# Row constants of a folded attention: products on ScalarE, adds on GpSimd, in a new order round the second norm

**Trace summary.** One profiled execution on the slowest core, in us unless ns is written; L12 is line 12 of the kernel. 1 busy time (PEld: TensorE's weight loads), 2 busy tenths in 40 slices (PEclk: granted clock), 3 DMA queues, 4 the chain that ended last, 5 costly groups with the idle time before them and its releaser, 6 DMA issues. The chain is left out here.

```text
span 170.9 us, 3032 instructions; the slowest of 8 cores (167.5 to 170.9 us)
## 1 busy us (share of the span) xinstructions
PE 155.3 (91%) x1145; PEld 122.6 (72%) x1145; DVE 107.0 (63%) x209; ACT 80.2 (47%) x146; POOL 82.7 (48%) x97
## 2 busy tenths in 40 slices
PE   6489899999999969999988799979989999988993
PEld 2246697979797737779877479859977665556992
DVE  0023838666784786699897897566988774116841
ACT  3011614434252240252657779924986767153620
POOL 4002394868982399549989495043996000010000
PEclk9858999999999996999999999999999999999999
DMA  2999999999999208989500000000000000000001
GB/s 25 292 320 345 314 367 326 341 327 339 292 321 317 116 0 276 278 241 342 219 4 0 0 0 0 4 0 0 0 4 0 2 4 0 0 0 0 4 0 61
DMA packets 6897, 23.42 MB, mean 137 GB/s; under 512 B 995, under 2 KB 2147, under 8 KB 6244
## 3 DMA queue, kind: packets, MB, share of 16 engines
q1 hardware_dynamic: 6884, 23.24, 41.9%
HBM read 22.98 MB, written 0.26 MB: 136 GB/s over the span
## 5 line engine op out<-in xcount | busy, mean ns | idle before, releaser
L385 POOL TENSOR_TENSOR rowc<-rowc,bvw 128x256 f32<-128x256 f32 x32 | 24.5, 765 | 2.5
L459 PE MATMUL ps<-ring,ctxT 128*64 128x256 f32 x128 | 18.3, 431 | 2.9 <-DMA ring<-in_wgroups 2.9
L351 POOL TENSOR_TENSOR rstd<-vareps,mhalf 128x2 f32<-128x2 f32 x4 | 2.8, 701 | 34.4 <-DVE vareps L1223 22.1
L459 PEld LDWEIGHTS ps<-ring,ctxT 128*64 128x64 f32 x128 | 9.4, 152 | 9.6 <-issue 4.7
L459 PEld LDWEIGHTS ps<-kT,ring 128*128 128x128 f32 x128 | 14.9, 192 | 1.7 <-issue 1.7
L459 PE MATMUL ps<-kT,ring 128*128 128x65 f32 x128 | 15.3, 273 | 0.9 <-DVE WK_lo L1021 0.7
L379 POOL TENSOR_TENSOR bvw<-ring,consts 128x1024 f32<-128x1024 f32 x8 | 15.6, 1949 | 0.4
L359 POOL TENSOR_TENSOR w_lo<-ring,w_hi 128x2048 fp32r<-128x2048 f32 x3 | 14.3, 4758 | 0.8 <-ACT w_hi L902 0.6
L871 ACT ACTIVATE kv_raw<-ps 128x512 f32<-128x512 f32 x8 | 4.8, 595 | 20.2 <-PE ps L459 20.2
L1195 DVE TENSOR_REDUCE mx<-ps 128x2 f32<-128x640 f32 x16 | 13.0, 822 | 1.8 <-PE ps L459 1.4
L885 ACT ACTIVATE p_sb<-p_sb 128x520 f32<-128x520 f32 x8 | 5.1, 637 | 12.2 <-DVE p_sb L1042 12.2
(11 more groups left out here) (166 smaller groups left out, 430.4 us busy)
## 6 DMA issues: line engine op xcount, KB each, us to landing
ring<-in_wgroups SPq DMA_DIRECT2D x32, 512.0 KB, 15.1
ring<-in_wmlp SPq DMA_DIRECT2D x4, 1024.0 KB, 10.3
l1w<-in_l1w SPq DMA_DIRECT2D x1, 1024.0 KB, 13.2
rows_bc<-in_rows SPq DMA_DIRECT2D x4, 128.0 KB, 13.0
x_sb<-in_x SPq DMA_DIRECT2D x1, 256.0 KB, 8.5
out<-out_sb SPq DMA_DIRECT2D x2, 128.0 KB, 1.8
consts<-in_consts SPq DMA_DIRECT2D x1, 99.0 KB, 5.9
ctxT<-in_ctxT SPq DMA_DIRECT2D x1, 64.0 KB, 2.4
```

The source lines that it names most:

```text
L351: nc.gpsimd.tensor_tensor(rstd[:], vareps[:], mhalf[:].unsqueeze(1).broadcast_to([P, QT, 1]), ALU.pow).then_inc(sem("rstd_done"), 1)
L385: nc.gpsimd.tensor_tensor(rowc[:, g // NG], rowc[:, g // NG], bvw[:, h], ALU.add).then_inc(sem("rowc_done"), 1)
L459: return pe.matmul(o, w, r, start=start, stop=stop, **k)
```

**Old kernel.**

| what | value |
|---|---|
| time, median of 3 runs | 174.03 us |
| time of the profiled execution | 172.96 us |
| span of the profiled core (slowest) | 170.9 us |
| spans of the 8 cores | 167.5 to 170.9 us |
| granted TensorE clock of the 8 cores | 0.97 to 1.00 |
| TensorE busy | 155.3 us (91%) |
| VectorE busy | 107.0 us (63%) |
| ScalarE busy | 80.2 us (47%) |
| GpSimd busy | 82.7 us (48%) |
| `bvw` products on GpSimd | 8 x 1949 ns |
| `rowc` adds on GpSimd | 32 x 765 ns |

**Task.**

```python
x = res + _cross_attention(layer_norm(x), ctx, wq, bq, wk, bk, wv, bv, wo, bo, bias_k, bias_v)

# in _cross_attention
vh = jnp.concatenate([vh, jnp.broadcast_to(bias_v, (b, 1, H, K))], axis=1)
weights = jax.nn.softmax(logits, axis=-1)
ctx = jnp.einsum('bhqt,bthk->bqhk', weights, vh).reshape(b, q_len, H * K)
return ctx @ wo + bo
```

**Patch.** The products move to ScalarE as four activations per group, one for each head, each with the bias value as its scale, so that `bvw_done` counts heads and no longer groups. GpSimd keeps the adds. The adds of group 4 now stand ahead of the second norm's root, those of group 5 wait for the norm's low halves, and those of groups 6 and 7 change their places. TensorE adds the first layer's row constant (R(0)) behind A(5).

```diff
@@ -290,7 +290,7 @@
 
                     wait(sp, used[kind], g - SLOTS + 1)
                     if kind == "o":
-                        wait(sp, "bvw_done", g - SLOTS + 1)
+                        wait(sp, "bvw_done", GH * (g - SLOTS + 1))
                     sp.dma_start(wring(g, kind), a["wgroups"][g, KINDS.index(kind)]
                                  ).then_inc(sem(f"w{kind}_in{g % SLOTS}"), 16)
 
@@ -312,7 +312,7 @@
             def mlp_loads(n):
 
                 sp.wait_ge(sem("kfold_mm"), SLOTS + n + 1)
-                sp.wait_ge(sem("bvw_done"), SLOTS + n + 1)
+                sp.wait_ge(sem("bvw_done"), GH * (SLOTS + n + 1))
                 sp.wait_ge(sem("vfold_mm"), SLOTS + n + 1)
                 for half in range(2):
                     sp.dma_start(w_full[n][:, W_HALF[half]], a["wmlp"][n][:, W_HALF[half]]
@@ -374,12 +374,7 @@
 
             def row_constant(g):
 
-                w_in(pool, g, "o")
-                wait(pool, "rowc_done", GH * g)
-                nc.gpsimd.tensor_tensor(bvw[:], wring(g, "o").rearrange("p (h d) -> p h d", d=D),
-                                        const("biasv", g * GH, (g + 1) * GH).unsqueeze(2).broadcast_to([P, GH, D]), ALU.mult
-                                        ).then_inc(sem("bvw_done"), 1)
-                pool.wait_ge(sem("bvw_done"), g + 1)
+                pool.wait_ge(sem("bvw_done"), GH * (g + 1))
                 for h in range(GH):
                     wait(pool, "rowc_done", GH * g + h)
                     nc.gpsimd.tensor_tensor(rowc[:, g // NG], rowc[:, g // NG], bvw[:, h], ALU.add
@@ -392,9 +387,11 @@
             row_constant(0)
             for g in range(2, NG):
                 query_bias(g); row_constant(g - 1)
-            row_constant(NG - 1); query_bias(NG)
+            row_constant(NG - 1); query_bias(NG); row_constant(NG)
             root(1)
-            query_bias(5); row_constant(4); row_constant(5); query_bias(6); query_bias(7); row_constant(6); row_constant(7)
+            query_bias(5)
+            pool.wait_ge(sem("hTl_done"), 2 * DC)
+            row_constant(5); row_constant(6); query_bias(6); query_bias(7); row_constant(7)
             low_weights(0, (0,))
             root(2)
 
@@ -598,7 +595,7 @@
             Bk(0); Tkv(1); C(0); Bk(1); E(0)
             for g in range(2, NG + 1):
                 A(g); C(g - 1); Tkv(g); E(g - 1); Ft(g - 2); Bk(g); Gv(g - 2)
-            R(0); Ft(3); A(5); Gv(3); Tkv(5); C(4); Bk(5); turn_norm(1)
+            Ft(3); A(5); R(0); Gv(3); Tkv(5); C(4); Bk(5); turn_norm(1)
             A(6); E(4); A(7); E(5); Tkv(6); C(5); Tkv(7); Bk(6); Ft(4); C(6); E(6); Bk(7); Gv(4); Ft(5); E(7)
             Ft(6); C(7); Gv(5); Gv(6); Ft(7); R(1); Gv(7)
 
@@ -875,6 +872,14 @@
                 wait(act, "logit_mm", g - NG + 1)
                 A_(bqk_hi[:, g % NG], bqk[:, g % 2], ACT.Copy).then_inc(sem("bqkh_done"), 1)
 
+            def weighted_bias(g):
+
+                w_in(act, g, "o")
+                wait(act, "rowc_done", GH * g)
+                for h in range(GH):
+                    A_(bvw[:, h], wring(g, "o")[:, h * D:(h + 1) * D], ACT.Copy, scale=const("biasv", g * GH + h, g * GH + h + 1)
+                       ).then_inc(sem("bvw_done"), 1)
+
             def vw_hi(g):
                 act.wait_ge(sem("vfold_mm"), g + 1)
                 wait(act, "av_mm", g - NG + 1)
@@ -905,17 +910,16 @@
             act.wait_ge(sem("pool_const"), 1)
             A_(warm_act[:], ones[:, 0:1], ACT.Exp)
             act.wait_ge(sem("const_in"), 16)
-            kv_out(0); kv_out(1); turned_norm(0); bqk_high(0); wk_hi(0); vw_hi(0); bqk_high(1); wk_hi(1); exp(0)
+            kv_out(0); kv_out(1); turned_norm(0); bqk_high(0); wk_hi(0); vw_hi(0); bqk_high(1); wk_hi(1); exp(0); weighted_bias(0)
             for g in range(2, NG):
-                kv_out(g); vw_hi(g - 1); bqk_high(g); pt_hi(g - 2); exp(g - 1); wk_hi(g)
-            kv_out(4); vw_hi(3); pt_hi(2); exp(3); wk_hi(4)
-            bqk_high(4); pt_hi(3); kv_out(5); vw_hi(4); bqk_high(5); wk_hi(5); turned_norm(1)
-            kv_out(6); exp(4); kv_out(7); vw_hi(5); exp(5); bqk_high(6); wk_hi(6); bqk_high(7); pt_hi(4); vw_hi(6); wk_hi(7); exp(6)
+                kv_out(g); vw_hi(g - 1); bqk_high(g); pt_hi(g - 2); exp(g - 1); wk_hi(g); weighted_bias(g - 1)
+            kv_out(4); vw_hi(3); weighted_bias(3); pt_hi(2); exp(3); wk_hi(4)
+            bqk_high(4); weighted_bias(4); pt_hi(3); kv_out(5); vw_hi(4); bqk_high(5); wk_hi(5); turned_norm(1)
+            weighted_bias(5); kv_out(6); exp(4); weighted_bias(6); kv_out(7); vw_hi(5); exp(5); weighted_bias(7); bqk_high(6); wk_hi(6); bqk_high(7); pt_hi(4); vw_hi(6); wk_hi(7); exp(6)
             pt_hi(5); w_high(0, 0); pt_hi(6); exp(7); w_high(0, 1); vw_hi(7); pt_hi(7); w_high(0, 2); w_high(0, 3)
 
             act.wait_ge(sem("vfold_mm"), G)
             act.wait_ge(sem("kfold_mm"), G)
-            act.wait_ge(sem("bvw_done"), G)
             for part in range(len(W_PART)):
                 w_high(1, part)
```

**After the run.** The edit cost 0.57% of the run time.

| | before | with the change |
|---|---|---|
| median time | 173.65 us (14 runs) | 174.82 us (14 runs) |
| ratio | | 1.0057, 95% interval 1.0039 to 1.0075 |
| slowest span of the profiled execution | 170.9 us | 173.0 us |
| mean span of its 8 cores | 169.5 us | 171.4 us |

The change makes the kernel slower by 0.57%, 1.0 us by the ratio. Ratios compare fast runs alone: 2 of the 14 runs before (180.09 and 179.78 us) and one of 10 each with the order alone (173.47 us) and with the high half of group 3 early (186.87 us) were in the chip's slower state. First the spans and clocks of three of the eight cores, then four lines of the page of the slowest one (core 2).

The account below looks back on a forecast made before the run. Between 20 and 60 us TensorE was taken to set the pace, with ScalarE feeding it just in time. A loss of 5.1 us less a gain of 3.3 gave +1.8, so 175.8 us, range 173.0 to 178.3.

Parts of the forecast that it names:

- Four products ahead of kv_raw of group 2: On ScalarE, four products take about 1.9 us; the copy, the transposes and all behind them move by about 1.8 us.
- the first term: In the two groups after group 2's transposes, adds start later and hold up the query bias: about +1.0 us in all.
- the second term: Group 3's products wait until group 2's four adds empty bvw, and stand ahead of pT_hi: about +0.9 us.
- the third: Group 4's query bias waits for group 3's adds, group 4's products follow, the next pT_hi waits for both: about +1.4 us.
- Silence on GpSimd during the norm's halves: At the second norm, VectorE makes hT_hi and hT_lo faster, so TensorE's wait at 64.09 should go: 1.65 us gained.
- The fall of the clock behind that wait: Behind TensorE's wait at 64.09, the clock's fall cost projections and logits about 1.7 us, counted as gain.
- Layer two: Less contention later may give 0.8 us; group 7's products ahead of the high halves of WK take back 0.8.
- The way to the other side: Adds' later place hides behind TensorE's work; only 1.8 us lost against 3.3 gained, about 172.5 us; chance of faster 0.17.

Follow-up runs that it names:

- the order alone: Against the change: products back on GpSimd, new places of the adds and of R(0) kept; 173.23 us, ratio 1.0003 to the kernel before.
- the high half of group 3 early: Against the change: pT_hi of group 3 ahead of the query bias and products of group 4 on ScalarE; 173.29 us, ratio 0.9984 to the kernel before.

**Why the prediction was wrong.**

The main cause of the outcome: the products stand in ScalarE's list ahead of copies that TensorE needs at once. Ahead of the second norm the change loses 4.05 us on every core (from the second key fold to the norm's transposes 39.07 us before, 43.12 us with the change). With the products left on GpSimd and only the new order kept, the same stretch took 39.38 us, so 0.31 us goes with the order and 3.7 us with the products. Two of the products' places put right, one at a time, gave back 2.15 us (those of group 0 ahead of exp(0)) and 0.95 us (pT_hi of group 3 ahead of those of group 4). Behind the norm only 1.97 us come back, or 3.5 us on a core whose clock fell there before. The kernel went from 173.65 to 174.82 us, 1.0 us by the ratio. 175.8 us had been forecast, +1.8: the direction was right and the size nearly double.

1. *Four products ahead of kv_raw of group 2 move everything by about 1.8 us.* Nearly right: it measured 1.59 us. They took 1.69 us, not the 1.9 assumed. With them put ahead of exp(0), into a time in which ScalarE idled, the kernel took 172.31 us, a ratio of 0.9939 to the kernel before, and this loss was gone. The Trainium skill (ScalarE: Activation LUTs, What ACT_TABLE_LOAD costs) gives 186 ns plus 0.833 ns per element for one activation, 93 ns more for a pointer operand and 93 ns of overlap between neighbours; for four of 256 elements that is an estimate of 1.69 us, and the trace agrees.

2. *The adds hold up the query bias, +1.0; group 3's products wait for the adds, +0.9; the next pT_hi waits for both, +1.4.* This is the step that failed, in its size: these three terms of 3.3 us measured 2.45. From start to start on TensorE, the weighted sums of groups 0 and 1, where the first term falls, came 0.5 us later than before; the sum of group 2, the second term, lost another 0.47 and that of group 3, the third, another 1.45. So the last term was right, and the first two were twice too large. The mechanism is in the trace. The products of group 3 start 0.10 us after the last add of group 2, and pT_hi of group 3 comes 1.97 us after bqk_hi, behind the products of group 4. Before, each pT_hi started 0.64 us behind the start of its transposes; with the change it was 1.29, 0.69, 1.40 and 3.12 us for groups 0 to 3, which is 0.65, 0.05, 0.76 and 2.48 us later. Part of each delay fell into slack between that copy and TensorE's use of it. With pT_hi of group 3 put ahead of the products of group 4 (173.29 us) the weighted sum of group 3 came 1.23 us earlier. With the products of group 0 put ahead of exp(0), the 0.5 us of the first term was gone too. Loss in all: 5.1 forecast, 4.05 measured.

3. *Silence on GpSimd during the norm's halves takes TensorE's wait of 1.65 us away.* Right: the norm's transposes to E(4), the logits of group 4, went from 4.13 to 2.46 us, 1.67 less. With the products on ScalarE but GpSimd's adds left beside the halves the wait was 1.29 us and the kernel took 178.01 us. With the products back on GpSimd and only the new order kept it was gone too, 2.45 us from the norm to E(4), so the silence does it and not the products' leaving. The Trainium skill (SBUF — State Buffer, Who interferes with whom) says that GpSimd and VectorE share a port pair, that VectorE's casts can take it, that an operation with two inputs in SBUF contends with GpSimd's reads for it, and that one with at most one input there, outside the modes of two ports, does not. The trace agrees: the casts went from 0.81 and 0.96 us to 0.28 and 0.29, the subtractions with both inputs in SBUF from 0.90 and 0.91 to 0.42 and 0.43, while WK_lo, with one input in PSUM, stayed at 0.70.

4. *The fall of the clock behind that wait, 1.7 us.* Its size was about right (E(4) to the third norm 34.17 us with it, 32.60 without, 1.57 more), but it was booked for the time as a whole. In the profiled execution it fell there on two cores of eight, and with the change on none. Over more executions a mean granted clock of 0.97, that of core 3 of before with its fall, stands on 15 of 160 cores of before, and such a core was the slowest in 11 of its 20 executions; with the change none of 112 cores shows it. The mean core was 2.2 us slower (169.54 us and 171.76) and the mean slowest core 1.7 us (171.19 and 172.89). These are not all of one chip: the mean times of the same executions are 1.5 us apart, where the ratio gives 1.0. Taking off the 0.5 us between, an estimate, leaves 1.7 for the mean core and 1.2 for the slowest. The stretches give the same for the mean core: 2.1 us, less 1.57 on two cores of eight.

5. *Layer two: 0.8 won, 0.8 lost.* The loss is where it was put: WK_hi of group 6 stands behind the products of group 7, and TensorE has a new wait of 1.17 us at the logits of group 6. The wait of 0.85 us for pn, the normalised weights, is gone, and the stretch in all is 0.30 us shorter. So both terms were larger than forecast, 1.2 lost and 1.5 won, and that they nearly cancel is luck.

With the loss at its measured 4.05 us the forecast's own sum would have been +0.7 to +0.8 us, against the 1.0 of the ratio. That it comes so near is luck in part: the sum books the fall of the clock for every core, though it fell on two of eight. This does little harm only because the time is that of the slowest core, and that was mostly one with the fall.

The way to the other side, that the adds' later place hides behind TensorE's own work, did not come true: 2.45 us of it showed.

What stays open: the three waits that the rows name in these 2.45 us (0.31, 0.42 and 0.88) add up to 1.61. Of the other 0.84 us, 0.20 shows with the new order alone too, and about 0.25 is overlap: before, a weighted sum started up to 0.19 us ahead of the modelled end of the matmuls in front of it, which a bracket does not count. The last 0.4 us, ahead of the sum of group 3, has no name. No run took the wait of 0.42 us away by itself, and none had both of the better places at once.

**What to carry to other kernels.**

Work moved to an engine with 47% busy time is free only where that engine idles at that place of its list: the same four activations cost 1.6 us behind one exp and nothing ahead of it. Before moving, find in the timeline a gap as long as the work, and see whose buffer it waits for. A gain behind a wait may turn into the next wait, so look where the next engine is needed: with the products left on GpSimd the new order won 1.68 us at the norm, and a wait of 2.16 us for GpSimd's query bias two groups later, with the fall of the clock behind it, left the time at 173.23 us, a ratio of 1.0003.

**What the runs showed of the hardware.**

A wait of TensorE of 1.65 us (before, 2 of 8 cores), of 2.16 us (products on GpSimd in the new order, 4 of 8) or of 1.87 us (products on ScalarE, the adds of group 4 beside the norm's halves, 3 of 8) was followed on some cores by a stretch at the lower clock, and not on others with the same waits. In it the granted clock was 0.50 or 0.51 and two matmuls of 128x260 took 0.64 us in place of 0.40. It cost 1.55 to 1.57 us, and on one core it lasted twice as long and cost 3.14. A wait of 1.29 us, and with the change the largest one there, 1.17 us, was followed by it on no core. Which cores fall was not found out.

Cores of one execution reach the second key fold between 18.8 and 22.2 us, and differ by less than 0.1 us per stretch from there to the second norm. So a difference of two kernels is read far more exactly from such stretches than from the spans.
